# Attention in an adaLN block: value products in smaller groups, the mask added by VectorE, equal unit widths

## The chip, the cores and the metric

The kernel runs on one core of a Trainium2 chip. The metric is the device time of one execution in microseconds (us). The profile comes from one more execution, recorded with the hardware profiler; its engines are TensorE (PE for matmuls, PEld for weight loads), VectorE (DVE), ScalarE (ACT), GpSimd (POOL) and SyncE (SP).

## The reference

One transformer block on 2048 tokens of width 256, all in float32:

```python
h = layernorm(x) * (1 + ca) + sa
norm_q, norm_kv = rmsnorm(h @ W_cq), rmsnorm(h @ W_ckv)          # ranks 128 and 64
query = concat(norm_q @ W_dq_nope, rope(norm_q @ W_dq_rope))     # 16 heads of 128 + 64
key = concat(norm_kv @ W_dk_nope, rope(h @ W_krope) / 16)
scores = where(causal, query @ key.T / sqrt(192), -1e9)
out = (softmax(scores) @ (norm_kv @ W_dv)) @ W_o
x = x + ga * out
x = x + gb * ffn(layernorm(x) * (1 + cb) + sb)                   # quantized gate, up, down; 704 hidden
```

The weights around the attention are absorbed: per head a query row has 128 numbers (64 against the latent `norm_kv`, 64 rotated), keys are shared by all heads, and the attention sums the 64-wide latent rows `vals` themselves.

## The kernel before, in words

`prepare` normalizes the input and makes keys (`k_hi`, `k_lo`), query latents (`nq_hi`, `nq_lo`) and `vals`. `attend` runs the 16 heads. `last_layers` does the output projection and the feed-forward part.

In `attend` a head has 16 query tiles of 128 rows (`NT`). Tile i sees i + 1 key blocks of 128, cut into units of at most four blocks (`UNITS`; 40 units a head, `NU`). Before, a tile's units are full (512 keys) but for its last one. A unit goes through these stages:

- `score` (PE, L783 to L797): three float32r matmuls into one of five score banks (`sbank`); the last unit of each tile also has the causal mask added by a bfloat16 matmul of an identity with the mask (L796).
- `maximum` (DVE, L853 to L865): row maximum of the unit; after a tile's last unit the maximum over its units, negated (L864).
- `exponentials` (ACT, L931 to L938): exponentials into `prob` with the row sum. A tile's first one waits for the maximum over all its units.
- transposes (PE, L825): one per block, into a work bank (`wbank`, three in all). The unit is then moved to the probability buffer `pt` by ACT if its number is even (`move_even`, L953), by DVE if it is odd (`move_odd`, L873).
- `values` (PE, L799 to L815): per chunk of four tiles (512 query columns) one product for each key block, alternating between partitions 0 to 63 and 64 to 127 of a work bank. The lower and upper half are added afterwards: ACT copies the upper rows out (`low_rows`, L945), DVE adds the lower ones (`take_outputs`, L881), which frees the bank.

The product with a full block covers 512 columns; the four blocks on the diagonal cover 512, 384, 256 and 128. The half of the array that each uses is chosen by

```python
half = j % 2 if j < full + 2 else (j + 1) % 2
```

Each head also projects the next head's queries in four chunks (`project`, L776; `QP_AFTER`), which ACT takes from a work bank and POOL rotates and splits (`parts`). POOL then multiplies the head's outputs by the reciprocal sums, which pass through memory in SP's DMAs.

The three work banks are used in rotation by transposed units ("t"), value products ("o") and query projections ("q"); `bank_order` writes the order out, and before a use PE waits until the use three places earlier has been taken (`bank_free`). The order of all work is written out by step v: at step v PE runs the value products of `PV_BEFORE[v]`, transposes unit v, computes the scores of the units that `LEAD_S` brings due, and projects; DVE and ACT follow `LEAD_M` and `LEAD_E`. All queues are in order. Steps 6 to 45 make one head; units 40 to 45 are the first of the next head.

Of the kernel before, what the change touches and what calls it, by code (L numbers as in the profile page):

```python
# [9 lines left out]
BF16 = mybir.dt.bfloat16  # L10
# [41 lines left out]
QP_AFTER = {9: 0, 17: 1, 26: 2, 38: 3}  # L52
DVE_CHUNKS = 2
PV_BEFORE = {7: 0, 23: 1, 34: 2, 42: 3}


def width(v):

    i = TILE_OF[v % NU]
    return min(CH, (i + 1) * P - (v % NU - FIRST[i]) * CH)  # L60


def chunk_of(v):

    return TILE_OF[v % NU] // TPC + NC * (v // NU)

# [47 lines left out]
BANK = {use: n % WBANKS for n, use in enumerate(USES)}  # L114
BEFORE = {use: USES[n - WBANKS] for n, use in enumerate(USES) if n >= WBANKS}
assert (NU + 2 * NC) % WBANKS == 0
assert all(USES[-k] == ("t", START + NU - k) for k in range(1, WBANKS + 1))


def adaln_block(nc, x, w_cq, q_scale, w_qn, w_qr, w_ckv, kv_scale, w_kn, w_v, w_kr, w_o,  # L120
                wq_gate, s_gate, wq_up, s_up, wq_down, s_down, cond, w_mod,
                ident_in, mask_in, cos_q, sin_q, cos_k, sin_k, out):
    rl_dram = nc.dram_tensor("rl_scratch", [S], F32).ap()
    ot_dram = nc.dram_tensor("ot_scratch", [NH * KVR, S], F32).ap()

    with ExitStack() as whole:
        def alloc(ctx, name, shape, dt):
            return ctx.enter_context(nc.sbuf_tensor(name, shape, dt))

# [5 lines left out]
        identb = alloc(whole, "identb", [P, P], BF16)  # L135
        maskb = alloc(whole, "maskb", [P, P], BF16)
# [36 lines left out]
        att.close()  # L173
        last_layers(nc, g, alloc)


def prepare(nc, g, alloc):
# [4 lines left out]
    ident, identb, maskb, mod, eps, kvs = (g[k] for k in ("ident", "identb", "maskb", "mod", "eps", "kvs"))  # L182
# [4 lines left out]
    with ExitStack() as ctx:  # L187
# [45 lines left out]
        mk32 = sb("mk32", [P, P])  # L233
# [23 lines left out]
        consts_ready = sem("consts_ready")  # L257
# [48 lines left out]
        def _(sp):  # L306
            sp.dma_start(ident[:, :], ident_in).then_inc(s_small, 16)
            sp.dma_start(mk32[:, :], mask_in).then_inc(s_small, 16)
# [49 lines left out]
        def _(dve):  # L358
# [9 lines left out]
            did(dve.tensor_copy(identb[:, :], ident[:, :]))  # L368
            did(dve.tensor_copy(maskb[:, :], mk32[:, :]), consts_ready)
# [286 lines left out]
def attend(nc, g, alloc):  # L656
# [4 lines left out]
    ident, identb, maskb = g["ident"], g["identb"], g["maskb"]  # L661
# [3 lines left out]
    with ExitStack() as ctx:  # L665
# [18 lines left out]
        pt = [sb(f"pt{b}", [P, n, CH]) for b, n in ((0, 12), (1, 16))]  # L684
# [13 lines left out]
        scored = sem("scored")  # L698
        unit_max = sem("unit_max")
# [15 lines left out]
        def transposed(v):  # L715

            i, n = TILE_OF[v % NU], width(v) // P
            j0, r = (v % NU - FIRST[i]) * TPC, i % TPC
            return pt[(i // TPC) % 2][:, j0:j0 + n, r * P:(r + 1) * P]
# [5 lines left out]
        parked = pt[0][:, TPC:12, :]  # L725
# [21 lines left out]
        def outputs(c):  # L747
            return wbank[BANK[("o", c)]]
# [14 lines left out]
        def _(pe):  # L763
            def bank_free(h, use, last=False):

                kind, n = BEFORE[use]
                if last and (kind == "q" or kind == "t" and n >= NU):
                    return
                if kind == "t":
                    wait_moved(pe, h, n)  # L770
                elif kind == "q":
                    pe.wait_ge(q_taken, after(h, NC, NC + n + 1))
                else:
                    pe.wait_ge(o_taken, after(h, NC, 1 + n + 1))
# [8 lines left out]
            def score(h, v):  # L783
# [7 lines left out]
                b, k0 = sbank[u % SBANKS], (u - FIRST[i]) * CH  # L791
# [7 lines left out]
            def values(h, c, at_end=False):  # L799

                last = FIRST[TPC * c + 3] + UNITS[TPC * c + 3] - 1
                kind, n = BEFORE[("o", c)]
                if kind == "t" and not (at_end and n >= NU):
                    last = max(last, n)
                else:
                    bank_free(h, ("o", c), at_end)
# [45 lines left out]
        def _(dve):  # L852
            def maximum(h, v):  # L853
# [3 lines left out]
                dve.wait_ge(scored, after(h, NU, v + 1))  # L857
                if UNITS[i] == 1:
# [8 lines left out]
            def move_odd(h, v):  # L867
# [3 lines left out]
                if starts_chunk(v) or starts_chunk(v - 1):  # L871
                    dve.wait_ge(pv_done, after(h, NC, chunk_of(v) + 1))
                dve.tensor_copy(transposed(v), turned_bank(v)).then_inc(odd_moved, 1)  # L873

            def take_outputs(h, c):
                dve.wait_ge(on_ready, after(h, NC, c + 1))
                dve.wait_ge(tmp_ready, after(h, NC, c + 1))
                q0 = low_from(c)
                if q0:
                    dve.tensor_copy(oraw[:, c * CH:c * CH + q0], outputs(c)[0:KVR, 0:q0])  # L880
                dve.tensor_tensor(oraw[:, c * CH + q0:(c + 1) * CH], outputs(c)[0:KVR, q0:CH], tmp[:, q0:CH],  # L881
                                  ALU.add).then_inc(o_taken, 1)

            def step(h, v, last=False):
# [19 lines left out]
                if v >= START and v in PV_BEFORE:  # L904
                    take_outputs(h, PV_BEFORE[v])
# [18 lines left out]
            for c in range(NC - 2, NC):  # L924
                cols = slice(c * CH, (c + 1) * CH)
                dve.wait_ge(o_taken, NC * (NH - 1) + 1 + c + 1)
# [3 lines left out]
        def _(act):  # L930
# [9 lines left out]
            def low_rows(h, c):  # L940

                act.wait_ge(pv_done, after(h, NC, 2 + c + 1))
                act.wait_ge(o_taken, after(h, NC, 1 + c))
                q0 = low_from(c)
                act.activation(tmp[:, q0:CH], outputs(c)[KVR:P, q0:CH], ACT.Copy).then_inc(tmp_ready, 1)  # L945

            def move_even(h, v):
# [3 lines left out]
                if starts_chunk(v) or starts_chunk(v - 1):  # L951
                    act.wait_ge(pv_done, after(h, NC, chunk_of(v) + 1))
                act.activation(transposed(v), turned_bank(v), ACT.Copy).then_inc(even_moved, 1)  # L953

            def step(h, v, last=False):
# [7 lines left out]
                if v >= START and v in PV_BEFORE:  # L963
                    low_rows(h, PV_BEFORE[v])
# [3 lines left out]
            for c in range(NC):  # L968
                act.wait_ge(qp_done, c + 1)
                act.activation(first_y[c][:, :], wbank[c % WBANKS][:, :], ACT.Copy).then_inc(q_taken, 1)  # L970
# [11 lines left out]
        def _(pool):  # L982
# [15 lines left out]
            def norm_outputs(h, chunks):  # L998
                pool.wait_ge(rb_loaded, after(h, 16, 16))
                for c in chunks:  # L1000
                    cols = slice(c * CH, (c + 1) * CH)
                    pool.wait_ge(o_taken, after(h, NC, 1 + c + 1))
# [474 lines left out]
```

## Time and profile before

| | |
|---|---|
| median of 3 runs | 1256.25 us (1255.05 to 1257.87) |
| the profiled execution: time, span | 1256.34 us, 1254.6 us |
| PE busy | 1180.7 us, 94% of the span |
| DVE, ACT, POOL busy | 775.0, 730.0, 589.2 us (62, 58, 47%) |
| granted TensorE clock, mean | 0.974 |

The heads take from about 86 us to 1076 us of the span. Durations of PE instructions in the profile include their way through the array, so they overlap; what a matmul costs the next one is read from start to start.

### The profile page before, as it was taken

The numbers are of one execution on the slowest core, as the hardware profiler recorded it, in microseconds if no ns is written. First come the engines' busy times: TensorE is split into PE (matmuls) and PEld (weight loads), VectorE is DVE, ScalarE is ACT, GpSimd is POOL, SyncE is SP. The second block draws the span as 40 slices with busy tenths as digits, with TensorE's granted clock in tenths as the row PEclk, the third lists the DMA queues.
The fourth block names the chain that finished last, engine by engine and source line by source line (L and its number), as shares of the span: only waits on it lengthen the run. The fifth ranks groups of instructions, "written<-read, shape, count | busy, mean of one in ns | idle before, by whom it ended". The sixth has DMA issues, their size and how long they took to land. (4 is left out here: it accounts for less than half of the span.)

```text
span 1254.6 us, 22182 instructions
## 1 busy us (share of the span) xinstructions
PE 1180.7 (94%) x6874; PEld 867.9 (69%) x6874; DVE 775.0 (62%) x1671; ACT 730.0 (58%) x1888; POOL 589.2 (47%) x511
## 2 busy tenths in 40 slices
PE   5859999999999999999999999999999999599997
PEld 5737676767676767676767676767777776387886
DVE  3887565657575757575757575656566565466664
ACT  2637575757575757575757575756666666254221
POOL 2537474656565565655656474746565540100000
PEclk8879999999999999999999999999999999799999
DMA  9220010000000000000010101010101010550000
GB/s 264 68 70 1 2 33 15 19 17 17 17 17 17 17 17 17 17 17 21 13 30 4 34 0 34 0 34 0 34 0 34 0 34 1 179 191 1 18 17 33
DMA packets 23161, 42.36 MB, mean 34 GB/s; under 512 B 5920, under 2 KB 15776, under 8 KB 20704
## 3 DMA queue, kind: packets, MB, share of 16 engines
q1 hardware_dynamic: 22496, 39.16, 11.7%
q0 software_dynamic: 640, 2.88, 0.8%
q8 instruction: 14, 0.23, 0.1%
q14 instruction: 11, 0.09, 0.0%
HBM read 31.42 MB, written 10.62 MB: 34 GB/s over the span
## 5 line engine op out<-in xcount | busy, mean ns | idle before, releaser
L861 DVE TENSOR_REDUCE mx<-scores 128x1 f32<-128x512 f32 (+2 forms) x576 | 350.2, 619 | 161.6 <-PE scores L797 155.0
L937 ACT ACTIVATE prob<-scores,nm 128x512 f32<-128x512 f32 (+3 forms) x640 | 395.6, 626 | 88.2 <-DVE nm L864 78.1
L825 PE MATMUL work<-ident,prob 128*128 128x128 f32 x2176 | 327.4, 276 | 11.9 <-ACT prob L937 6.9
L825 PEld LDWEIGHTS work<-ident,prob 128*128 128x128 f32 x2176 | 258.5, 141 | 73.4 <-issue 19.2
L953 ACT ACTIVATE pt<-work 128x512 f32<-128x512 f32 (+2 forms) x320 | 179.3, 560 | 202.6 <-PE work L825 200.7
L793 PE MATMUL scores<-k_hi,q_hi 128*128 128x512 f32 (+3 forms) x640 | 273.5, 427 | 9.4 <-DVE q_lo L745 6.4
L797 PE MATMUL scores<-k_hi,q_lo 128*128 128x512 f32 (+3 forms) x640 | 253.3, 396 | 0.0
L813 PE MATMUL work<-pt,vals 128*64 128x512 f32 (+3 forms) x1280 | 247.8, 533 | 0.9 <-DVE pt L873 0.9
L733 POOL TENSOR_TENSOR yc<-y,cosr 64x512 f32<-64x512 f32 x60 | 77.0, 1283 | 336.7 <-ACT y L962 336.7
L794 PE MATMUL scores<-k_lo,q_hi 128*128 128x512 f32 (+3 forms) x640 | 233.8, 365 | 0.0
L813 PEld LDWEIGHTS work<-pt,vals 128*64 128x64 f32 x1280 | 100.9, 136 | 143.6 <-issue 130.7
L873 DVE COPY pt<-work 128x512 f32<-128x512 f32 (+3 forms) x320 | 184.2, 576 | 16.8 <-PE work L825 16.3
L793 PEld LDWEIGHTS scores<-k_hi,q_hi 128*128 128x128 f32 x640 | 121.8, 190 | 25.2 <-DVE q_lo L745 7.6
L797 PEld LDWEIGHTS scores<-k_hi,q_lo 128*128 128x128 f32 x640 | 124.1, 194 | 16.4
L937 ACT ACTIVATION_READ_ACCUMULATOR prob<-scores,nm 128x1 f32 x640 | 132.5, 207 | 0.0
L794 PEld LDWEIGHTS scores<-k_lo,q_hi 128*128 128x128 f32 x640 | 122.9, 192 | 3.7
L881 DVE TENSOR_TENSOR oraw<-work,tmp 64x384 f32<-64x384 f32 (+1 forms) x64 | 41.3, 645 | 116.3 <-ACT tmp L945 116.3
L1003 POOL TENSOR_TENSOR sinr<-oraw,cosr 64x512 f32<-64x512 f32 x62 | 78.7, 1298 | 70.6 <-DMA cosr<-rl_scratch 70.6
L745 POOL TENSOR_TENSOR q_lo<-y,q_hi 128x512 fp32r<-128x512 f32 x60 | 76.8, 1279 | 4.7
L735 POOL TENSOR_TENSOR ys<-y,sinr 32x512 f32<-32x512 f32 x60 | 76.6, 1277 | 4.7
L741 POOL TENSOR_TENSOR q_hi<-y,zeros 128x512 fp32r<-128x512 f32 x60 | 76.6, 1276 | 4.7
L737 POOL TENSOR_TENSOR ys<-y,sinr 32x512 f32<-32x512 f32 x60 | 76.5, 1275 | 4.7
(202 smaller groups left out, 1257.0 us busy)
## 6 DMA issues: line engine op xcount, KB each, us to landing
cosr<-rl_scratch SPq DMA_DIRECT2D x16, 512.0 KB, 4.7
ot_scratch<-sinr SPq DMA_DIRECT2D x16, 512.0 KB, 4.2
ot<-ot_scratch SPq DMA_DIRECT2D x16, 512.0 KB, 8.8
xs<-in_L_attn_x_dram SPq DMA_DIRECT2D x4, 512.0 KB, 14.7
xn<-in_L_attn_W_o_dram SPq DMA_DIRECT2D x1, 2048.0 KB, 8.3
x<-in_L_attn_x_dram SPq DMA_DIRECT2D x1, 2048.0 KB, 13.0
out_dram<-res SPq DMA_DIRECT2D x4, 512.0 KB, 2.9
z<-in_L_attn_W_dq_nope_dram POOLq DMA_DIRECT2D x1, 1024.0 KB, 7.2
```

What stands on the lines that cost most here:

```text
L733: eng.tensor_tensor(yc[rot, :], y[rot, :], cosr[rot, cols], ALU.mult).then_inc(chain, 1)
L745: eng.tensor_tensor(q_lo[:, cols], y[:, :], q_hi[:, cols].bitcast(F32), ALU.subtract).then_inc(q_ready, 1)
L793: pe.matmul(b[:, 0:n], q_hi[:, q], k_hi[:, k], start=True, stop=False)
L794: pe.matmul(b[:, 0:n], q_hi[:, q], k_lo[:, k], start=False, stop=False)
L797: pe.matmul(b[:, 0:n], q_lo[:, q], k_hi[:, k], start=False, stop=True).then_inc(scored, 1)
L813: ins = pe.matmul(outputs(c)[half * KVR:(half + 1) * KVR, q0:CH], vals[:, j, :], pt[c % 2][:, j, q0:CH], start=(j < 2), stop=(j >= full + 2))
L825: ins = pe.transpose(wbank[BANK[("t", v)]][:, k * P:(k + 1) * P], prob[:, v % SBANKS, k * P:(k + 1) * P], ident[:, :])
L861: dve.tensor_reduce(mx[:, i, k:k + 1], b, AX_X, ALU.max).then_inc(unit_max, 1)
L873: dve.tensor_copy(transposed(v), turned_bank(v)).then_inc(odd_moved, 1)
L937: act.activation(prob[:, v % SBANKS, 0:n], sbank[v % SBANKS][:, 0:n], ACT.Exp, bias=nm[:, i:i + 1], accum_out=lsum[:, i, k:k + 1]).then_in ...
L953: act.activation(transposed(v), turned_bank(v), ACT.Copy).then_inc(even_moved, 1)
L1003: pool.tensor_tensor(on[:, cols], oraw[:, cols], rb[:, cols], ALU.mult).then_inc(on_ready, 1)
```

## The change

- The mask is no longer a matmul. DVE adds it, 128 columns in place in the score bank, ahead of the last unit's maximum (`maximum`), and waits for its own addition.
- The blocks of a tile are spread evenly over its units (`blocks_of`): a tile of 9 blocks has units of 3, 3, 3 blocks where it had 4, 4, 1.
- Value products run for groups of 4, 3, 3, 2, 2, 2 tiles (`GROUPS`), six a head where there were four. The half of the array is always j % 2. The probability buffers are flat, 30 and 32 blocks of 128 columns, and a group's part is viewed with rows of its own width.
- Of the three work banks two rotate among the transposed units, and the third holds value products and query projections alone.
- The first head's queries are projected into score banks, and PE waits until ACT has taken all four before the first score. `parked` is a buffer of its own.
- The steps of the value products, projections and leads are set anew.

```diff
-LEAD_S = {1: [6], 2: [7, 6], 3: [5, 5, 5], 4: [7, 6, 6, 7]}
-LEAD_M = {1: [5], 2: [6, 6], 3: [5, 6, 5], 4: [7, 6, 6, 6]}
-LEAD_E = {1: [3], 2: [4, 3], 3: [2, 3, 3], 4: [3, 4, 3, 4]}
-MAXIMA_LAST = {3: [1, 2], 4: [1]}
+LEAD_S = {1: [6], 2: [7, 4], 3: [5, 6, 6], 4: [6, 6, 6, 7]}
+LEAD_M = {1: [5], 2: [6, 6], 3: [5, 6, 5], 4: [6, 6, 6, 5]}
+LEAD_E = {1: [3], 2: [4, 2], 3: [1, 3, 3], 4: [3, 4, 2, 4]}
+MAXIMA_LAST = {3: [1], 4: [1, 3]}
-QP_AFTER = {9: 0, 17: 1, 26: 2, 38: 3}
+QP_AFTER = {9: 0, 18: 1, 25: 2, 38: 3}
-PV_BEFORE = {7: 0, 23: 1, 34: 2, 42: 3}
+GROUPS = [(0, 4), (4, 3), (7, 3), (10, 2), (12, 2), (14, 2)]
+PV_BEFORE = {7: 0, 13: 1, 23: 2, 30: 3, 35: 4, 41: 5}
+LOW_AT = {7: 0, 13: 1, 23: 2, 30: 3, 35: 4, 41: 5}
+TAKE_AT = {7: 0, 12: 1, 23: 2, 30: 3, 35: 4, 41: 5}
+PT_COLS = [max((t + n) * n for t, n in GROUPS[b::2]) * P for b in range(2)]
+def blocks_of(i):
+    each, more = divmod(i + 1, UNITS[i])
+    return [each + (k < more) for k in range(UNITS[i])]
...
-BANK = {use: n % WBANKS for n, use in enumerate(USES)}
-BEFORE = {use: USES[n - WBANKS] for n, use in enumerate(USES) if n >= WBANKS}
+TURNED = [use for use in USES if use[0] == "t"]
+OTHERS = [use for use in USES if use[0] != "t" and use[1] >= 0]
+BANK = {use: n % (WBANKS - 1) for n, use in enumerate(TURNED)} | {use: WBANKS - 1 for use in OTHERS}
+BEFORE = {use: TURNED[n - WBANKS + 1] for n, use in enumerate(TURNED) if n >= WBANKS - 1}
+BEFORE |= {use: OTHERS[n - 1] for n, use in enumerate(OTHERS) if n}
...
-                if u == FIRST[i] + UNITS[i] - 1:
-                    pe.matmul(b[:, n - P:n], identb[:, :], maskb[:, :], start=False, stop=False)
...
-                full = TPC * c
-                for j in range(full + TPC):
+                full, tiles = GROUPS[n]
+                for j in range(full + tiles):
                     q0 = max(0, j - full) * P
-                    half = j % 2 if j < full + 2 else (j + 1) % 2
-                    ins = pe.matmul(outputs(c)[half * KVR:(half + 1) * KVR, q0:CH], vals[:, j, :],
-                                    pt[c % 2][:, j, q0:CH], start=(j < 2), stop=(j >= full + 2))
+                    ins = pe.matmul(outputs(n)[j % 2 * KVR:(j % 2 + 1) * KVR, q0:tiles * P], vals[:, j, :],
+                                    probs(n)[:, j, q0:tiles * P], start=(j < 2), stop=(j >= full + tiles - 2))
...
             for c in range(NC):
-                if c >= WBANKS:
-                    pe.wait_ge(q_taken, c - WBANKS + 1)
-                project(wbank[c % WBANKS], c, wq_hi[:, 0, :], wq_lo[:, 0, :])
+                project(sbank[c], c, wq_hi[:, 0, :], wq_lo[:, 0, :])
+            pe.wait_ge(q_taken, NC)
...
                 dve.wait_ge(scored, after(h, NU, v + 1))
+                if k == UNITS[i] - 1:
+                    dve.tensor_tensor(b[:, n - P:n], b[:, n - P:n], mask[:, :], ALU.add).then_inc(masked, 1)
+                    dve.wait_ge(masked, after(h, NT, i + 1 + NT * (v // NU)))
...
-                q0 = low_from(c)
+                q0, to = low_from(n), oraw[:, group_cols(n)]
                 if q0:
-                    dve.tensor_copy(oraw[:, c * CH:c * CH + q0], outputs(c)[0:KVR, 0:q0])
-                dve.tensor_tensor(oraw[:, c * CH + q0:(c + 1) * CH], outputs(c)[0:KVR, q0:CH], tmp[:, q0:CH],
-                                  ALU.add).then_inc(o_taken, 1)
+                    dve.tensor_copy(to[:, 0:q0], outputs(n)[0:KVR, 0:q0])
+                cols = slice(q0, GROUPS[n][1] * P)
+                dve.tensor_tensor(to[:, cols], outputs(n)[0:KVR, cols], tmp[:, cols], ALU.add).then_inc(o_taken, 1)
```

## Rows read from the trace of the kernel before

**Rows 1.** The page, busy tenths in 40 slices
```profile
PE   5859999999999999999999999999999999599997
PEclk8879999999999999999999999999999999799999
```

**Rows 2.** Busy time by engine over one head (us, with instruction counts)
```profile
506.41:567.68 61.27, 60.43 (x365) 43.15 (x365) 37.87 (x82) 39.76 (x108) 36.13 (x31) 1.00 0.07 17
```

**Rows 3.** Groups by line and form, PE
```profile
L796 PE MATMUL scores<-maskb,identb 128*128 128x128 bf16 x256 | 59.2, 231 | 0.0
```

**Rows 4.** Timeline of PE, 504 to 513 us
```profile
504.39 0.39 PE L797 MATMUL scores<-k_hi,q_lo 128*128 128x512 f32 x1
504.62 0.60 PE L825 MATMUL work<-ident,prob 128*128 128x128 f32 x4
...
505.53 0.23 PE L796 MATMUL scores<-maskb,identb 128*128 128x128 bf16 x1
505.57 0.48 PE L797 MATMUL scores<-k_hi,q_lo 128*128 128x512 f32 x1
505.88 0.60 PE L825 MATMUL work<-ident,prob 128*128 128x128 f32 x4
...
511.63 0.27 PE L794 MATMUL scores<-k_lo,q_hi 128*128 128x128 f32 x1
511.74 0.23 PE L796 MATMUL scores<-maskb,identb 128*128 128x128 bf16 x1
511.78 0.31 PE L797 MATMUL scores<-k_hi,q_lo 128*128 128x128 f32 x1
511.93 0.52 PE L825 MATMUL work<-ident,prob 128*128 128x128 f32 x3
...
512.94 0.34 PE L794 MATMUL scores<-k_lo,q_hi 128*128 128x384 f32 x1
513.12 0.23 PE L796 MATMUL scores<-maskb,identb 128*128 128x128 bf16 x1
```

**Rows 5.** Timeline of PE, two groups of value products
```profile
506.41 4.73 PE L813 MATMUL work<-pt,vals 128*64 128x512 f32 x24
511.07 0.66 PE L825 MATMUL work<-ident,prob 128*128 128x128 f32 x4
...
532.92 1.30 PE L813 MATMUL work<-pt,vals 128*64 128x512 f32 x8
534.15 0.87 PE L825 MATMUL work<-ident,prob 128*128 128x128 f32 x6
```

**Rows 6.** Timeline of PE and DVE, the waits of one head
```profile
513.92 0.63 PE L825 MATMUL work<-ident,prob 128*128 128x128 f32 x4 [0.34 <-ACT prob L937]
...
513.09 0.68 DVE L881 TENSOR_TENSOR oraw<-work,tmp 64x512 f32<-64x512 f32 x1 [0.67 <-ACT tmp L945]
...
528.90 0.63 PE L825 MATMUL work<-ident,prob 128*128 128x128 f32 x4 [0.29 <-DVE oraw L881]
...
561.82 0.44 PE L793 MATMUL scores<-k_hi,q_hi 128*128 128x384 f32 x1 [0.20 <-ACT prob L937]
```

**Rows 7.** Timeline of PE and DVE, units 11 to 13
```profile
538.61 1.47 PE L825 MATMUL work<-ident,prob 128*128 128x128 f32 x12
...
539.49 1.41 DVE L873 COPY pt<-work 128x512 f32<-128x512 f32 x2
```

**Rows 8.** Groups by line and form, DVE; last: durations of one line
```profile
L881 DVE TENSOR_TENSOR oraw<-work,tmp 64x384 f32<-64x384 f32 x16 | 8.7, 541 | 0.0
L880 DVE COPY oraw<-work 64x128 f32<-64x128 f32 x16 | 4.4, 273 | 0.0
...
L733 DVE TENSOR_TENSOR yc<-pt,cosr x1: 1648/1648/1648, 86.4 to 86.4; 64x512 f32<-64x512 f32 x1
```

**Rows 9.** Timeline of the last head: PE and DVE
```profile
1055.19 0.48 PE L797 MATMUL scores<-k_hi,q_lo 128*128 128x512 f32 x1
...
1067.92 0.16 DVE L898 TENSOR_REDUCE l<-lsum 128x4 f32<-128x16 f32 x1
```

More of the change, by code:

```diff
@@ L40, with group_of, first_in_group, group_units @@
 WBANKS = 3
-LEAD_S = {1: [6], 2: [7, 6], 3: [5, 5, 5], 4: [7, 6, 6, 7]}
-LEAD_M = {1: [5], 2: [6, 6], 3: [5, 6, 5], 4: [7, 6, 6, 6]}
-LEAD_E = {1: [3], 2: [4, 3], 3: [2, 3, 3], 4: [3, 4, 3, 4]}
-MAXIMA_LAST = {3: [1, 2], 4: [1]}
+LEAD_S = {1: [6], 2: [7, 4], 3: [5, 6, 6], 4: [6, 6, 6, 7]}
+LEAD_M = {1: [5], 2: [6, 6], 3: [5, 6, 5], 4: [6, 6, 6, 5]}
+LEAD_E = {1: [3], 2: [4, 2], 3: [1, 3, 3], 4: [3, 4, 2, 4]}
+MAXIMA_LAST = {3: [1], 4: [1, 3]}
 assert NU % SBANKS == 0
 START = 6
-QP_AFTER = {9: 0, 17: 1, 26: 2, 38: 3}
+QP_AFTER = {9: 0, 18: 1, 25: 2, 38: 3}
 DVE_CHUNKS = 2
-PV_BEFORE = {7: 0, 23: 1, 34: 2, 42: 3}
+GROUPS = [(0, 4), (4, 3), (7, 3), (10, 2), (12, 2), (14, 2)]
+NG = len(GROUPS)
+PV_BEFORE = {7: 0, 13: 1, 23: 2, 30: 3, 35: 4, 41: 5}
+LOW_AT = {7: 0, 13: 1, 23: 2, 30: 3, 35: 4, 41: 5}
+TAKE_AT = {7: 0, 12: 1, 23: 2, 30: 3, 35: 4, 41: 5}
+PT_COLS = [max((t + n) * n for t, n in GROUPS[b::2]) * P for b in range(2)]
+assert NG % 2 == 0
+def blocks_of(i):
+    each, more = divmod(i + 1, UNITS[i])
+    return [each + (k < more) for k in range(UNITS[i])]
+BLOCKS = [n for i in range(NT) for n in blocks_of(i)]
+BLOCK0 = [sum(blocks_of(i)[:k]) for i in range(NT) for k in range(UNITS[i])]
 def width(v):
-    i = TILE_OF[v % NU]
-    return min(CH, (i + 1) * P - (v % NU - FIRST[i]) * CH)
+    return BLOCKS[v % NU] * P
 def chunk_of(v):
     return TILE_OF[v % NU] // TPC + NC * (v // NU)
+def group_of(v):
+    return next(n for n, (t, k) in enumerate(GROUPS) if t <= TILE_OF[v % NU] < t + k) + NG * (v // NU)
+def first_in_group(v):
+    t = GROUPS[group_of(v) % NG][0]
+    return v % NU - FIRST[t] < 2
+def group_units(n):
+    t, k = GROUPS[n]
+    return FIRST[t], FIRST[t + k - 1] + UNITS[t + k - 1] - 1
+def group_cols(n):
+    t, k = GROUPS[n]
+    return slice(t * P, (t + k) * P)
+def group_behind(c):
+    return next(n for n, (t, k) in enumerate(GROUPS) if t + k >= TPC * (c + 1))
+def chunk_behind(n):
+    t, k = GROUPS[n]
+    return (t + k - 1) // TPC
 def starts_chunk(v):
@@ L113 @@
 USES = bank_order()
-BANK = {use: n % WBANKS for n, use in enumerate(USES)}
-BEFORE = {use: USES[n - WBANKS] for n, use in enumerate(USES) if n >= WBANKS}
-assert (NU + 2 * NC) % WBANKS == 0
-assert all(USES[-k] == ("t", START + NU - k) for k in range(1, WBANKS + 1))
+TURNED = [use for use in USES if use[0] == "t"]
[3 more added lines that the diff above has]
+BEFORE |= {use: OTHERS[n - 1] for n, use in enumerate(OTHERS) if n}
+BEFORE[OTHERS[0]] = ("o", -1)
+assert NU % (WBANKS - 1) == 0 and OTHERS[0][0] == "o" and OTHERS[-1] == ("o", NG - 1) and WBANKS == 3
 def adaln_block(nc, x, w_cq, q_scale, w_qn, w_qr, w_ckv, kv_scale, w_kn, w_v, w_kr, w_o,
@@ L134, in adaln_block @@
         ident = alloc(whole, "ident", [P, P], F32)
-        identb = alloc(whole, "identb", [P, P], BF16)
-        maskb = alloc(whole, "maskb", [P, P], BF16)
+        mask = alloc(whole, "mask", [P, P], F32)
         mod = alloc(whole, "mod", [P, 12], F32)
@@ L181, in prepare @@
                        "w_mod", "ident_in", "mask_in", "cos_k", "sin_k"))
-    ident, identb, maskb, mod, eps, kvs = (g[k] for k in ("ident", "identb", "maskb", "mod", "eps", "kvs"))
+    ident, mask, mod, eps, kvs = (g[k] for k in ("ident", "mask", "mod", "eps", "kvs"))
     SA, CA = g["SA"], g["CA"]
@@ L660, in attend @@
     wq_hi, wq_lo, lsum = g["wq_hi"], g["wq_lo"], g["lsum"]
[L661 removed]
+    ident, mask = g["ident"], g["mask"]
     cosr, sinr, s_rot, rl_dram, ot_dram = g["cosr"], g["sinr"], g["s_rot"], g["rl_dram"], g["ot_dram"]
@@ L683, in attend @@
         prob = sb("prob", [P, SBANKS, CH])
-        pt = [sb(f"pt{b}", [P, n, CH]) for b, n in ((0, 12), (1, 16))]
+        pt = [sb(f"pt{b}", [P, PT_COLS[b]]) for b in range(2)]
+        parked = sb("parked", [P, NC + 1, CH])
         mx = sb("mx", [P, NT, 4])
@@ L698, in attend @@
         scored = sem("scored")
+        masked = sem("masked")
         unit_max = sem("unit_max")
@@ L764, in bank_free @@
             def bank_free(h, use, last=False):
+                if use not in BEFORE:
+                    return
                 kind, n = BEFORE[use]
-                if last and (kind == "q" or kind == "t" and n >= NU):
+                if last and kind == "t" and n >= NU:
+                    return
+                if last and kind == "q":
+                    earlier = [m for k, m in OTHERS[:OTHERS.index(use)] if k == "o"]
+                    if earlier:
+                        pe.wait_ge(o_taken, after(h, NG, 1 + earlier[-1] + 1))
                     return
@@ L773, in bank_free @@
                 else:
-                    pe.wait_ge(o_taken, after(h, NC, 1 + n + 1))
+                    pe.wait_ge(o_taken, after(h, NG, 1 + n + 1))
             def project(b, c, wh_hi=wh_hi, wh_lo=wh_lo):
@@ L938, in exponentials, with low_rows @@
                                accum_out=lsum[:, i, k:k + 1]).then_inc(exp_done, 1)
[L940 to L945, printed above, removed]
+            def low_rows(h, n):
+                act.wait_ge(pv_done, after(h, NG, 2 + n + 1))
+                act.wait_ge(o_taken, after(h, NG, 1 + n))
+                cols = slice(low_from(n), GROUPS[n][1] * P)
+                act.activation(tmp[:, cols], outputs(n)[KVR:P, cols], ACT.Copy).then_inc(tmp_ready, 1)
             def move_even(h, v):
```

59 lines of the change are left out of this document (26 added, 33 removed).

## The prediction

> **What bounds the kernel now.** I read the page's slices first: PE is busy nine tenths or more from about 100 us to 1060 us, at the full granted clock, 2.4 GHz [rows 1]. These are the 16 heads, and all that the change touches lies in them. Next the busy times over one head, from the first value product of one chunk to the same product a head later: 61.27 us, of which PE is busy 60.43, DVE 37.87, ACT 39.76 and POOL 36.13 [rows 2]. So in this stretch PE sets the pace, and the other three have a third of their time free. A saving on PE is worth its full size there, and work moved to DVE costs nothing unless PE comes to wait for it.
>
> How much a PE instruction takes must not be read from the groups by line. The mask matmul has a mean of 231 ns and 59.2 us in all [rows 3], but these durations overlap. From start to start in the timeline, a 512-wide score matmul holds PE for 0.23 us, a 384-wide one for 0.18, a 128-wide one for 0.11 [rows 4]. A mask matmul hands on after 0.04 us, but the score matmul behind it takes 0.31 us instead of 0.23 (512 wide) or 0.15 instead of 0.11 (128 wide) [rows 4].
>
> Then the waits of one head. PE waits three times by the timeline [rows 6]; the rest of the 61.27 us is PE work end to end.
>
> **The change, part by part, per head.**
>
> *Mask off PE.* 16 masks. Each takes 0.04 us and slows the next matmul by 0.08, or by 0.04 in the four tiles whose last unit was 128 wide. 12 x 0.12 + 4 x 0.08 = 1.76 us saved on PE.
>
> *Equal widths.* Before: 28 units of 4 blocks, 4 each of 3, 2 and 1. After: 20 of 4, 17 of 3, 2 of 2, 1 of 1. With 0.23, 0.18, 0.12 (an estimate between its neighbours) and 0.11 us a pass, the sum goes from 8.08 to 8.01. Times three passes that is 0.2 us saved; a hundredth more or less on a pass moves it by 0.25. The number of units is the same, so maxima, exponentials and moves keep their number and their sum of columns.
>
> *Value products.* The columns are the same, 136 blocks of 128. A group of 12 blocks takes 4.66 us to the next transposes, the group of four diagonal blocks 1.23 [rows 5]. The two array halves work at once, and each matmul is two passes in the trace (24 for 12 blocks). Per half the groups differ by 2688 - 640 = 2048 columns and by 3.43 us, so a column costs 2 x 0.837 ns on its half, and a group costs 640 x 2 x 0.837 = 1.07 us plus 0.16 for start and end. Before, both halves had equal sums: 640 in each diagonal, 8704 columns a head. With j % 2 the longer half of the six groups has 768, 1280, 1792, 1536, 1792 and 2048 columns, 9216 in all. 512 x 2 x 0.837 = 0.86 us lost, as the transposes behind a group use the whole array. If they could begin beside the longer half, nothing would be lost; no row shows a ragged end, and I take the full price. Two more groups cost two more starts and ends: 0.16 plus about 0.09 on the way in (0.53 us from the four transposes to the first product, against 4 x 0.11) [rows 4, 5, 7], so 0.5 us.
>
> There are 23 more products (63 against 40), each narrower. What one costs beyond its columns is bounded below by nothing and above by putting all of the 0.16 us on the four matmul passes of each half: 0.04 x 23 = 0.92 us. Since a start and an end are seen to exist, I take nothing.
>
> The Trainium skill's page "TensorEngine Tiling (Array Packing)", section "Instruction Overhead", says that each matmul carries about 60 cycles of overhead, which speaks against narrower products. At 2.4 GHz an estimate by that page is 25 ns for each of 46 more passes, 1.15 us a head or 18 us in all. By the slope between the two groups above it would not show.
>
> *PE so far:* -1.76 - 0.2 + 0.86 + 0.5 = -0.60 us a head.
>
> *A bank of its own.* Two of the three waits belong to the rotation of three banks. Unit 36 is transposed into the bank that the value group of step 34 had: PE is held until DVE's addition (513.09, 0.68 us) is done, and starts at 513.92. Unit 44 has the bank of the last group: 528.90, put down to that addition [rows 6]. Both groups stand at even steps, where ACT first moves a unit. The bracketed idle is 0.34 and 0.29 us, but a modelled end lies about 0.17 behind the real one (0.48 against 0.31 for a masked 512-wide matmul [rows 4]), so they cost 0.5 and 0.46. With the bank apart they go: -0.97 us. In its place the next query projection or group waits for that addition, two steps or more later, which the PE work between covers (over 2 us at the tightest, step 7 to 9).
>
> *Two banks for transposes.* Now unit v needs the move of unit v - 2. Before, units 11, 12 and 13 were transposed in one run from 538.61 to 540.08, while the move of unit 11 began at 539.49 and lasted about 0.7 [rows 7]. Two banks in that order would have held unit 13 by 0.7 us. I find four such places in a head, this being the longest, so at most 2.8 us. In the new order a group of value products stands ahead of unit 13, and nearly every other pair has a score of 0.5 to 1.4 us or a group in between. Behind the wait on PE stand the scores, behind these DVE's maxima.
>
> *The mask on DVE.* One 128-column addition in a score bank. The nearest rows are an addition of 384 columns from a bank, 541 ns, and a copy of 128, 273 ns [rows 8]; I take 0.28 us. The bound below is nothing; above, an addition that met POOL's took 1648 ns for 512 columns, 0.41 for 128 by share and 0.65 if the fixed part is stretched too [rows 8]. 16 x 0.28 = 4.5 us, so DVE goes to 42 of 60 us. It lies on the chain from a tile's last score to its first exponential: 0.28 + 0.69 + 0.16 on DVE, then ACT. Behind it on DVE stand the next maximum and the odd move, for which PE's transposes wait. I followed the new order step by step with these durations: most exponentials come 0.3 to 2 us early; unit 28's comes late for the score of unit 33 at step 27 (by 0.3 to 0.7), and small waits of about 0.2 remain at two other steps. The old third wait, 0.20 in brackets [rows 6], may go. Net I take +0.5 us a head of new waits, between -0.4 and +2.8.
>
> *Start and end.* The score banks for the first projections remove no wait that lasts: the first score waits for DVE's split queries anyhow. In the last head the time from the last score to the last sum of exponentials is 12.7 us [rows 9], with a value group of 12 blocks and the bank wait in it. After, the group there is shorter, but two more groups have been done earlier. I put the two against each other, with 3 us either way.
>
> *Sum.* -0.60 - 0.97 + 0.5 = -1.07 us a head, times 16 = -17.1 us. The profiled execution took 1256.34 us (span 1254.6), within 0.1 us of the median of the runs, 1256.25. Forecast: 1239 us.
>
> **The rivals.**
>
> *Only the arithmetic:* the new waits eat the two old ones. -0.60 x 16 = -9.6, so 1247 us. For it speaks that queues in order give back slack that looks free.
>
> *No waits at all:* -0.60 - 0.97 - 0.4 = -1.97, so 1225 us. Value groups at six places spread PE's long stretches better. Against it: the place at step 27.
>
> *The chain through DVE decides (slower):* the masked addition takes 0.65 us, and the two banks pass every late odd move on to PE. The two-bank price is up to 2.8 us and the dearer mask adds 0.37 at the eight tiles with three or four units, 3.0: together up to 5.8 us against 1.57 gained, +4.2 us or +68 us at the worst. At half of this, 2.9 - 1.57 = +1.33 a head, 1278 us. It decides from 1.57 us of new waits a head on. Against it: DVE has 23 us free in a head, and additions that read a bank with POOL at work took their usual time [rows 8].
>
> *Narrow products cost a fixed time:* with the upper bound of 0.92 us a head, +14.7 on the forecast, 1254 us: no change. The rule of the page named above belongs here, and would give 1257.
>
> **How the numbers follow.** Forecast 0.56, only the arithmetic 0.15, no waits 0.09, DVE's chain 0.12, narrow products 0.08. The predicted time is that of the first. The range leaves out the lower part of "no waits" and the upper part of the DVE case: 1225 to 1262. The forecast's own range is 1231 to 1247. A change of 0.2% (2.5 us) is about what a measurement of this kernel can tell from none. Faster: forecast, arithmetic, no waits, less a little where the arithmetic runs thin, 0.78. Within 0.2%: narrow products and a light DVE case, 0.09. Slower: 0.13.
>
> **What would show it.** The head's period falls from 61.27 to about 60.2 us. No bfloat16 matmul stands between score matmuls, and each pass hands on after 0.23 or 0.18 us. The longest value group takes about 3.4 us plus 0.16, the first 1.3 plus 0.16. No wait of PE's transposes names DVE's addition of outputs; the waits left name exponentials or moves. DVE's masked addition has a mean near 0.28 us. Wrong would be: transposes that wait for moves at many steps, a masked addition of 0.5 us or more, or value groups longer than their longer half.

## The result, and the profile after

The changed kernel takes 1222.37 us (median of 4 runs, 1221.59 to 1224.23), the kernel before 1256.23 beside it (4 runs, 1255.05 to 1257.87): ratio 0.9732, 95% interval 0.9715 to 0.9749. That is 33.9 us, twice the forecast gain of 17, and 2.6 us below the range.

From the page of the changed kernel, the engines' totals, PE's busy slices and the granted clock:

```profile
PE 1156.9 (95%) x7354; PEld 908.9 (74%) x7354; DVE 853.8 (70%) x1957; ACT 740.7 (61%) x1920; POOL 589.0 (48%) x511
PE   4859999999999999999999999999999999599997
PEclk8779999999999999999999999999999999799999
```

The slices have the shape of [rows 1], and the clock is full through the heads, as before. So the gain is one of the heads' length. The busy times by engine over one head, with the same ends as in [rows 2]:

```profile
507.40:566.44 59.04, 59.04 (x395) 45.81 (x395) 42.85 (x100) 40.41 (x111) 36.15 (x31) 1.00 0.08 18
```

A head has fallen from 61.27 to 59.05 us (mean period over 13 heads: 59.05, row 59.04), by 2.21. PE is now busy in all of it; DVE has gone from 37.87 to 42.85. From the transposes of unit 6 in the first head to those in the last lie 15 periods, 33.15 of the 33.46 us by which the span has shrunk (1254.56 to 1221.10); the start and the last head together give the other 0.3.

The waits of PE between 100 and 1030 us, from the view of waits (us in total, times, longest), first the kernel before, then the changed one:

```profile
PE work L825 <- ACT prob L937: 5.1, 15, 0.3
PE work L825 <- DVE oraw L881: 4.4, 15, 0.3
PE scores L793 <- ACT prob L937: 2.9, 14, 0.2
```

```profile
PE scores L852 <- ACT prob L991: 0.7, 1, 0.7
```

All three waits of [rows 6] are gone, and this view shows nothing that recurs in their place. (The one of 0.7 us occurs once.) Modelled ends hide short waits, though, so I also took the time from each matmul's start to the next one's, its hand-over. What exceeds the usual, over all runs, for the same kind and width of matmul between the same kinds of neighbours is a wait, counted from 0.04 us up. By hand-overs the kernel before waits 1.63 us a head: 0.50 and 0.45 ahead of the transposes of units 36 and 44, 0.45 ahead of a score at step 28, and 0.23 in three small places. The changed one waits 0.24, all at one place. (Counted without regard to the matmul ahead, the slower pass behind a set of transposes, 512.04 to 512.36 below, goes in as a wait, and the sums are 1.72 and 0.36; an expectation below has the latter.) The place is step 27; in PE's timeline it stands at 545.89, under passes of the same kind that don't wait, at 511.80:

```profile
511.80 0.49 PE L877 MATMUL work<-ident,prob 128*128 128x128 f32 x3
512.04 0.48 PE L852 MATMUL scores<-k_hi,q_hi 128*128 128x512 f32 x1
512.36 0.40 PE L853 MATMUL scores<-k_lo,q_hi 128*128 128x512 f32 x1
...
545.65 0.40 PE L854 MATMUL scores<-k_hi,q_lo 128*128 128x512 f32 x1
545.89 0.49 PE L877 MATMUL work<-ident,prob 128*128 128x128 f32 x3
546.38 0.51 PE L852 MATMUL scores<-k_hi,q_hi 128*128 128x512 f32 x1
```

Three transposes hand on after 0.24 us at 511.80 and after 0.49 at 545.89. The score held there is that of unit 33, which needs the exponential of unit 28: the place that the prediction names. No brackets stand there, which is why the view of waits of PE has no row for it. The weight load of that score has them, and ACT's timeline has the exponential:

```profile
546.38 0.19 PEld L852 LDWEIGHTS scores<-k_hi,q_hi 128*128 128x128 f32 x1 [0.23 <-ACT prob L991]
...
545.55 0.68 ACT L991 ACTIVATE prob<-scores,nm 128x512 f32<-128x512 f32 x1
```

The value products, in PE's timeline (the last group of one head, then the first and second of the next; start, time, passes):

```profile
507.40 3.67 PE L865 MATMUL work<-pt,vals 128*64 128x256 f32 x32
511.00 0.44 PE L877 MATMUL work<-ident,prob 128*128 128x128 f32 x2
...
517.20 1.50 PE L865 MATMUL work<-pt,vals 128*64 128x512 f32 x8
518.63 0.98 PE L877 MATMUL work<-ident,prob 128*128 128x128 f32 x7
...
524.08 2.37 PE L865 MATMUL work<-pt,vals 128*64 128x384 f32 x14
526.38 0.55 PE L877 MATMUL work<-ident,prob 128*128 128x128 f32 x3
```

From start to the next transposes, the means over the heads are 1.435, 2.298, 3.157, 2.735, 3.167 and 3.598 us, 16.39 in all against 15.21 before (the four groups of which [rows 5] shows two). And DVE's masked addition, in the groups by line and form:

```profile
L910 DVE TENSOR_TENSOR scores<-scores,mask 128x128 f32<-128x128 f32 x256 | 74.0, 289 | 4.1 <-PE scores L854 4.0
```

289 ns, against 280 in the forecast.

### The profile page after: what moved, and what is told of

Same layout as the page of the kernel before. It is cut to its first block and busy times, and to the rows that moved or that the text cites. A ratio compares the mean times of both kernels' runs of the same rounds, so it can differ in the third digit from the quotient of the medians.

```text
span 1221.1 us, 24102 instructions
## 1 busy us (share of the span) xinstructions
PE 1156.9 (95%) x7354; PEld 908.9 (74%) x7354; DVE 853.8 (70%) x1957; ACT 740.7 (61%) x1920; POOL 589.0 (48%) x511
## 5 line engine op out<-in xcount | busy, mean ns | idle before, releaser
L915 DVE TENSOR_REDUCE mx<-scores 128x1 f32<-128x512 f32 (+1 forms) x576 | 348.9, 619 | 72.7 <-PE scores L854 62.4
L927 DVE COPY pt<-work 128x384 f32<-128x384 f32 (+2 forms) x320 | 193.7, 605 | 141.5 <-PE work L877 140.9
L852 PE MATMUL scores<-k_hi,q_hi 128*128 128x512 f32 (+3 forms) x640 | 269.2, 421 | 8.8 <-DVE q_lo L797 7.9
L865 PE MATMUL work<-pt,vals 128*64 128x256 f32 (+3 forms) x2016 | 268.8, 401 | 0.9 <-DVE pt L927 0.9
L854 PE MATMUL scores<-k_hi,q_lo 128*128 128x512 f32 (+3 forms) x640 | 232.7, 364 | 0.0
L865 PEld LDWEIGHTS work<-pt,vals 128*64 128x64 f32 x2016 | 142.3, 137 | 109.1 <-issue 64.3
L1007 ACT ACTIVATE pt<-work 128x512 f32<-128x512 f32 (+2 forms) x320 | 170.9, 534 | 61.9 <-PE work L877 58.8
L999 ACT ACTIVATE tmp<-work 64x384 f32<-64x384 f32 (+1 forms) x96 | 41.6, 434 | 126.2 <-PE work L865 125.8
L791 POOL TENSOR_TENSOR y<-yc,ys 64x512 f32<-64x512 f32 x60 | 76.8, 1280 | 4.7
L787 POOL TENSOR_TENSOR ys<-y,sinr 32x512 f32<-32x512 f32 x60 | 76.6, 1276 | 4.7
```

The source lines that it names most:

```text
L852: pe.matmul(b[:, 0:n], q_hi[:, q], k_hi[:, k], start=True, stop=False)
L865: ins = pe.matmul(outputs(n)[j % 2 * KVR:(j % 2 + 1) * KVR, q0:tiles * P], vals[:, j, :], probs(n)[:, j, q0:tiles * P], start=(j < 2), sto ...
L915: dve.tensor_reduce(mx[:, i, k:k + 1], b, AX_X, ALU.max).then_inc(unit_max, 1)
```

## Experiments

Theory and rival differ in what became of PE's waits. I had counted single places; the other reading is that the parts of the change work only together. So I did single parts on the kernel before, and undid single parts in the changed kernel. All ratios are to the kernel before, run on the same chip (medians 1256.70 to 1257.08).

### The mask on VectorE alone

The kernel before, with its steps, banks, widths and four groups; only the mask moves:

```diff
-                if u == FIRST[i] + UNITS[i] - 1:
-                    pe.matmul(b[:, n - P:n], identb[:, :], maskb[:, :], start=False, stop=False)
...
+                if k == UNITS[i] - 1:
+                    dve.tensor_tensor(b[:, n - P:n], b[:, n - P:n], mask[:, :], ALU.add).then_inc(masked, 1)
+                    dve.wait_ge(masked, after(h, NT, i + 1 + NT * (v // NU)))
```

> The kernel before with one part of the change alone: DVE adds the mask, PE no longer does; banks, groups, widths and steps are those of before. Theory (PE sets the pace and DVE's slack hides the addition): 1.76 us a head less, 28 us in all, about 1228 us. Rival (the addition lengthens the chain from a tile's last score to its first exponential, and PE waits): under half of it, 1242 us or more, with more waits of PE on exponentials.

Measured: 1257.34, ratio 1.0003 (0.9993 to 1.0013). Nothing is gained; a head takes 61.44 us. The theory that DVE's slack hides the addition falls. By the forecast's price PE has 1.76 us less to do in a head, and the head is 0.17 longer, so the waits grew by 1.9; by hand-overs they are 3.5 a head against 1.63. The waits of this kernel (its three largest groups in the view):

```profile
PE work L821 <- ACT prob L936: 10.0, 15, 0.7
PE work L821 <- DVE oraw L880: 6.3, 15, 0.4
PE scores L791 <- ACT prob L936: 5.9, 30, 0.2
```

One place shows plainly how a saving becomes a wait. PE and DVE in the timeline, the value group of step 34 and what follows:

```profile
507.57 4.73 PE L809 MATMUL work<-pt,vals 128*64 128x512 f32 x24
...
514.07 0.34 PE L793 MATMUL scores<-k_hi,q_lo 128*128 128x384 f32 x1
515.08 0.63 PE L821 MATMUL work<-ident,prob 128*128 128x128 f32 x4 [0.67 <-ACT prob L936]
```

```profile
514.25 0.68 DVE L880 TENSOR_TENSOR oraw<-work,tmp 64x512 f32<-64x512 f32 x1 [0.41 <-ACT tmp L944]
```

Counted from the group's start, the last score matmul starts at 6.50 us. Before, it came 0.04 behind the mask at 513.12 [rows 4], so at 6.75 after 506.41 [rows 5]. DVE's addition starts at 6.68 in both, and the transposes of unit 36 at 7.51 in both (513.92 - 506.41 [rows 6], 515.08 - 507.57 here). The time of this place is set from the end of the group, through ACT's copy and DVE's addition, for which unit 36's bank waits. What PE saves ahead of it, it waits. The brackets name ACT's exponentials, in both kernels, though it is the later addition that ends it.

### The banks alone

The kernel before, with the bank assignment of the change: two banks in turn for transposes, the third for query projections and outputs. The first head's projections go into score banks with it, as in the change, which touches the start alone.

```diff
-BANK = {use: n % WBANKS for n, use in enumerate(USES)}
+TURNED = [use for use in USES if use[0] == "t"]
+OTHERS = [use for use in USES if use[0] != "t" and use[1] >= 0]
+BANK = {use: n % (WBANKS - 1) for n, use in enumerate(TURNED)} | {use: WBANKS - 1 for use in OTHERS}
...
```

> The kernel before with the banks alone: two rotate among the transposed units, the third holds value products and query projections. Mask on PE, four groups and the steps of before. Theory (the gain on waits is not the bank's alone, the new steps are needed): the two waits for DVE's addition go (0.96 us a head), but units are transposed before the move of the unit two back at four places, up to 0.7 us each, about 1.7 us in all: net +0.7 us a head, about 1268 us. Rival (the bank of its own is what removed the waits): -0.96 us a head, 1241 us.

Measured: 1277.74, ratio 1.0161 (1.0144 to 1.0178); a head takes 62.61 us. The theory has the sign, and the loss is larger than it said. Its waits:

```profile
PE work L831 <- DVE pt L878: 21.8, 44, 0.7
PE scores L803 <- ACT prob L942: 3.0, 15, 0.2
```

The additions of outputs are gone from the list. In their place stand DVE's moves of odd units, three a head in this view; by hand-overs PE waits 2.9 us a head, 2.0 of it ahead of three units (0.83, 0.57 and 0.58) whose bank an odd unit holds. In the old order of steps, two banks cost more than the waits for the additions.

### The mask added twice

The changed kernel; the second addition leaves masked scores masked, but doubles DVE's new work.

```diff
...
+                    dve.tensor_tensor(b[:, n - P:n], b[:, n - P:n], mask[:, :], ALU.add).then_inc(masked, 1)
+                    dve.wait_ge(masked, after(h, 2 * NT, 2 * (i + NT * (v // NU)) + 2))
```

> The changed kernel with the mask added twice (the second addition changes no probability: it makes the masked scores still lower). 0.28 us more at 16 tiles a head on DVE and on the chain to the exponentials. Theory (DVE's free third hides it): at most 0.3 us a head, 1222 to 1227 us. Rival (the chain through DVE is close to the bound): 1 us a head or more, 1238 us and up.

Measured: 1253.13, ratio 0.9965 (0.9951 to 0.9979), 30.8 us over the changed kernel. A head takes 60.84 us. Of 16 x 0.289 = 4.6 us more on DVE, 1.79 come out at the end, though DVE is busy only 47.5 of 60.84 us. So DVE's free time is not slack where the mask stands. The waits:

```profile
PE scores L852 <- ACT prob L993: 9.9, 32, 0.4
PE work L865 <- DVE pt L929: 8.7, 15, 0.6
```

### Value products with the halves evened

The changed kernel, with the choice of array half of the kernel before where it evens the halves (the first two groups):

```diff
...
+                    half = j % 2 if tiles == 2 or full % 2 or j < full + 2 else (j + 1) % 2
...
```

> The changed kernel with the halves of the array evened out on the diagonals of the first two groups (longer half 640 instead of 768 columns, and 1152 instead of 1280). Theory (a group lasts as long as its longer half): 2 x 128 x 2 x 0.833 ns = 0.43 us a head, 6.8 us in all, about 1215.5 us. Rival (the ragged end is filled or hidden in waits): no change, 1222 us.

Measured: 1217.01, ratio 0.968 (0.9664 to 0.9696); a head takes 58.67 us, 0.39 less than after the change. The first group goes from 1.435 to 1.228 us, the second from 2.298 to 2.092: 0.207 and 0.206 for 128 columns less on the longer half. A group lasts as long as its longer half.

### The mask back on TensorE

The changed kernel, with the bfloat16 mask matmul of before in place of DVE's addition.

```diff
+                if u == FIRST[i] + UNITS[i] - 1:
+                    pe.matmul(b[:, n - P:n], identb[:, :], maskb[:, :], start=False, stop=False)
...
-                if k == UNITS[i] - 1:
-                    dve.tensor_tensor(b[:, n - P:n], b[:, n - P:n], mask[:, :], ALU.add).then_inc(masked, 1)
-                    dve.wait_ge(masked, after(h, NT, i + 1 + NT * (v // NU)))
```

> The changed kernel with the mask back on PE as a matmul; all else, the new steps too, as changed. Theory (in the changed kernel PE hardly waits, 0.36 us a head, so what PE is given it pays in full): +1.76 us a head, less 0.36 if the last wait goes with DVE's addition: +1.4 to +1.76, 1245 to 1250 us. Rival (the addition on DVE is paid in waits here as it was with the steps of before): under +0.5 us a head, 1230 us or less.

Measured: 1253.46, ratio 0.9975 (0.9963 to 0.9986), 31.1 us over the changed kernel. A head takes 61.05 us, 2.0 more, with the same one wait of 0.24 as the changed kernel's. Here the mask costs what it takes on PE. In PE's timeline the mask hands on after 0.05 us and the pass behind it after 0.32:

```profile
545.12 0.23 PE L860 MATMUL scores<-maskb,identb 128*128 128x128 bf16 x1
545.17 0.48 PE L861 MATMUL scores<-k_hi,q_lo 128*128 128x512 f32 x1
545.49 0.60 PE L884 MATMUL work<-ident,prob 128*128 128x128 f32 x4
```

### The old leads in the changed kernel

How many steps ahead each unit's score, maximum and exponential are issued, as in the kernel before:

```diff
-LEAD_S = {1: [6], 2: [7, 4], 3: [5, 6, 6], 4: [6, 6, 6, 7]}
-LEAD_M = {1: [5], 2: [6, 6], 3: [5, 6, 5], 4: [6, 6, 6, 5]}
-LEAD_E = {1: [3], 2: [4, 2], 3: [1, 3, 3], 4: [3, 4, 2, 4]}
-MAXIMA_LAST = {3: [1], 4: [1, 3]}
+LEAD_S = {1: [6], 2: [7, 6], 3: [5, 5, 5], 4: [7, 6, 6, 7]}
+LEAD_M = {1: [5], 2: [6, 6], 3: [5, 6, 5], 4: [7, 6, 6, 6]}
+LEAD_E = {1: [3], 2: [4, 3], 3: [2, 3, 3], 4: [3, 4, 3, 4]}
+MAXIMA_LAST = {3: [1, 2], 4: [1]}
```

> The changed kernel with the leads of before (LEAD_S, LEAD_M, LEAD_E, MAXIMA_LAST); groups, their steps, banks, widths and the mask as changed. Theory (the new leads are what makes room for DVE's addition and the two banks): waits of 1 us a head or more come back, 1238 us and up. Rival (the places of the six value groups make the room, whatever the leads): under 0.3 us a head, up to 1227 us.

Measured: 1267.39, ratio 1.0084 (1.0067 to 1.0101), 45 us over the changed kernel and slower than the kernel before. A head takes 61.91 us. All its waits in the view are for DVE's odd moves; by hand-overs they come to some 3.0 us a head:

```profile
PE work L877 <- DVE pt L927: 20.7, 45, 0.8
PE work L865 <- DVE pt L927: 16.4, 15, 1.1
```

### Equal widths alone

The kernel before, with the unit widths of the change:

```diff
...
+    each, more = divmod(i + 1, UNITS[i])
+    return [each + (k < more) for k in range(UNITS[i])]
...
```

> The kernel before with equal unit widths alone. Theory (PE's sum of passes falls by 0.2 to 0.5 us a head and the waits stay): 1248 to 1253 us. Rival (with the leads of before the other order of widths brings waits): 1256 us or more.

Measured: 1250.67, ratio 0.995 (0.9933 to 0.9966); a head takes 60.96 us, 0.31 less. The waits don't quite stay: by hand-overs they are 1.46 a head, 0.17 less, as the one at step 28 has fallen from 0.45 to 0.22. So 0.14 is left for the passes.

### Four groups in the changed kernel

Groups of four tiles at odd steps near the old ones; the buffers of the first projections are laid into a probability buffer, which those groups make room for.

```diff
-GROUPS = [(0, 4), (4, 3), (7, 3), (10, 2), (12, 2), (14, 2)]
-PV_BEFORE = {7: 0, 13: 1, 23: 2, 30: 3, 35: 4, 41: 5}
+GROUPS = [(0, 4), (4, 4), (8, 4), (12, 4)]
+PV_BEFORE = {7: 0, 23: 1, 35: 2, 43: 3}
...
```

> The changed kernel with four groups of four tiles again, at steps 7, 23, 35 and 43 (halves j % 2, a bank of their own, new leads). On PE alone this is 1.2 us a head less: two starts and ends fewer, and a longer half of 8704 + 4 x 128 columns, as many as with six groups. Counted so only the starts and ends are saved, 0.5 us a head. Theory (six groups at spread steps give ACT and DVE time in the long stretches between; four do not): waits of 1 to 3 us a head, 1230 to 1262 us. Rival (the leads alone keep waits away): -0.5 us a head, 1214 us.

Measured: 1252.74, ratio 0.997 (0.9958 to 0.9981), 30.4 us over the changed kernel, although the four groups take 16.04 us a head and the six 16.39, and have two entries of 0.09 fewer. A head takes 61.10 us. Its waits:

```profile
PE work L877 <- DVE pt L927: 18.1, 16, 1.1
PE scores L852 <- ACT prob L991: 10.6, 15, 0.7
```

The first is unit 13, which has its bank from unit 11, with no group ahead of it any more.

### Both halves equal in every group

The changed kernel with the evened halves, and in the four groups where the halves differ by 128 columns one product is cut, so that a 64-column piece runs on the other half:

```diff
...
+                    if j == full + full % 2 and (tiles == 2 or full % 2):
+                        parts.append((j, 1 - half, to - P // 2, to))
+                        to -= P // 2
...
```

> The changed kernel with both halves of the array equally long in every group: the first two as in the run with even halves, and in the other four a piece of 64 columns of one diagonal product goes to the other half. Theory (a group lasts as long as its longer half, a piece costs its columns): another 4 x 64 x 2 x 0.833 ns = 0.43 us a head beyond that run, so 0.82 in all, about 1210 us. Rival (narrow pieces cost a fixed time, or shorter groups uncover waits): 1215 us or more.

Measured: 1210.44 (5 runs, 1210.03 to 1211.07), ratio 0.9631 (0.9617 to 0.9645). It is faster than both kernels; a head takes 58.30 us. The third to sixth groups take 3.067, 2.645, 3.077 and 3.508 us, 0.090 less each. The window of a head, and the third group in PE's timeline:

```profile
502.65:560.95 58.30, 58.30 (x404) 46.24 (x403) 42.84 (x100) 40.49 (x111) 36.22 (x31) 1.00 0.08 18
...
532.73 3.14 PE L872 MATMUL work<-pt,vals 128*64 128x384 f32 x22
535.79 0.66 PE L885 MATMUL work<-ident,prob 128*128 128x128 f32 x4
```

### The second group two steps later

The changed kernel, with the group of tiles 4 to 6 at step 15, so that unit 13 is transposed ahead of it; the steps at which ACT and DVE take its outputs move with it:

```diff
-PV_BEFORE = {7: 0, 13: 1, 23: 2, 30: 3, 35: 4, 41: 5}
+PV_BEFORE = {7: 0, 15: 1, 23: 2, 30: 3, 35: 4, 41: 5}
...
```

> The changed kernel with the second value group two steps later, at 15 instead of 13. Theory (that group hides the move of unit 11 from unit 13, since units 11, 12 and 13 are transposed in one run with two banks): a wait of about 1.2 us a head at unit 13, 1238 to 1243 us. Rival (the place of a group matters little): up to 1228 us.

Measured: 1245.66, ratio 0.9909 (0.9894 to 0.9925), 23.3 us over the changed kernel for the place of one group. A head takes 60.50 us. PE and DVE in the timeline at unit 13:

```profile
533.27 0.93 PE L877 MATMUL work<-ident,prob 128*128 128x128 f32 x7
535.42 0.52 PE L877 MATMUL work<-ident,prob 128*128 128x128 f32 x3 [1.22 <-ACT prob L991]
```

```profile
533.47 0.30 DVE L910 TENSOR_TENSOR scores<-scores,mask 128x128 f32<-128x128 f32 x1
533.81 0.56 DVE L915 TENSOR_REDUCE mx<-scores 128x1 f32<-128x384 f32 x1
534.40 0.16 DVE L918 TENSOR_REDUCE nm<-mx 128x1 f32<-128x3 f32 x1
534.58 0.69 DVE L927 COPY pt<-work 128x512 f32<-128x512 f32 x1
```

Unit 11's move stands on DVE behind a masked addition, a maximum and its closing reduction, and ends at 535.27; unit 13's transposes begin 0.15 later. The wait is for the move, whatever the brackets name.

### The new leads in the kernel before, without and with the mask on VectorE

The first is the kernel before with the leads of the change. The second adds the mask on DVE; both keep the old banks, widths and four groups.

> The kernel before with the new leads alone (LEAD_S, LEAD_M, LEAD_E, MAXIMA_LAST); mask on PE, three banks in rotation, four groups, old widths. Theory (leads pay only together with the banks and the groups' places; the two waits for DVE's addition stay): between -0.4 and +0.5 us a head, 1249 to 1264 us. Rival (the leads removed the waits): -1.3 us a head, 1235 us.

> The kernel before with the mask on DVE and the new leads; three banks in rotation, four groups, old widths. With the old leads the mask on DVE brought nothing (2.0 us a head saved on PE, as many in waits). Theory (the four long groups and the rotation keep the waits, whatever the leads): 1245 to 1260 us. Rival (the leads are what makes room for the addition): 1.3 us a head less or more, 1235 us or less.

Measured: 1259.34, ratio 1.0025 (1.0015 to 1.0035), and 1252.58, ratio 0.9966 (0.9956 to 0.9976); a head takes 61.42 and 61.17 us. Against the same leads without it, the mask on DVE is worth 6.8 us here, still far from the 28 us that PE's 1.76 a head would be. By hand-overs the new leads alone take away the wait at step 28 (0.45), but one at step 31 grows from 0.11 to 0.54, and those ahead of units 36 and 44 stay. The waits of the second:

```profile
PE scores L791 <- ACT prob L936: 14.9, 30, 0.7
PE work L821 <- ACT prob L936: 10.0, 15, 0.7
PE work L821 <- DVE oraw L880: 6.1, 15, 0.4
```

## Why the prediction fell short

Four of the runs make a square, the mask against all the rest of the change:

| | mask on PE | mask on DVE |
| --- | --- | --- |
| steps, banks, groups, widths of before | 1256.2 | 1257.3 |
| those of the change | 1253.5 | 1222.4 |

Either side alone gives nothing to 3 us; both give 34. The prediction added the parts, each at its own price. The direction was right, and so were most prices; what failed is the price of the waits, which no single part of the change sets.

Term by term, us a head:

| term | forecast | measured | from |
| --- | --- | --- | --- |
| mask off PE | -1.76 | -2.00 | mask back in the changed kernel |
| equal widths | -0.20 | -0.14 | widths alone, 0.31 without the 0.17 of waits |
| value products, two more groups | +1.36 | +1.36 | 16.39 - 15.21, two entries of 0.09 |
| old waits gone, new ones | -0.47 | -1.39 | hand-overs, 1.63 to 0.24 |
| sum | -1.07 | -2.17 | period: -2.21 |

0.04 us of the period stay unassigned.

**Mask off PE.** The mechanism was right, a hand-over of 0.04 and a slower pass behind. The size was off mainly because I priced it at the old widths: there, 4 of the 16 masks stand ahead of a 128-wide pass, which loses 0.03 by hand-overs; with equal widths it is one, and 15 x 0.12 + 0.07 = 1.87 of the 2.00 are accounted for.

**Equal widths.** Near the forecast, but not for its reason alone. A 384-wide pass takes 0.17 us, not 0.18 (516.24, 516.41 and 516.58 in PE's timeline below), and there are 51 of them where 12 were, which by itself would save more. Against that, a pass behind transposes or behind a mask loses 0.08 to 0.09 us if it is 256 wide or more and 0.03 if it is 128 wide (by hand-overs), and with the mask on PE, as in the run with the widths alone, only 2 such passes a head are 128 wide where 8 were.

```profile
516.24 0.34 PE L853 MATMUL scores<-k_lo,q_hi 128*128 128x384 f32 x1
516.41 0.34 PE L854 MATMUL scores<-k_hi,q_lo 128*128 128x384 f32 x1
516.58 0.34 PE L852 MATMUL scores<-k_hi,q_hi 128*128 128x384 f32 x1
```

**Value products.** Right, and the evened halves bear out that the 512 extra columns of the longer halves were a loss of their own. The products' count costs next to nothing. On one half a 512-wide pass takes 429 ns from start to start (kernel before) and a 256-wide one 216 (changed kernel), so each further column costs (429 - 216) / 256 = 0.832; I take 0.833. Over its longer half's columns at 2 x 0.833 ns, a group takes 0.155 us with 8 passes and 0.186 with 32, so about 2.6 ns for each further pass on a half. By that the rival "narrow products" falls. The Trainium skill's page "TensorEngine Tiling (Array Packing)", section "Instruction Overhead", says that each matmul carries about 60 cycles of overhead, by an estimate 25 ns at 2.4 GHz. The rows here don't show that.

**The waits: the step that failed.** It reads "Net I take +0.5 us a head of new waits". The two old waits for DVE's addition were sized rightly, 0.95 by hand-overs against 0.97, and they went. The wait at step 27 came, with 0.24 a little less than the 0.3 to 0.7 named. The "small waits of about 0.2" at two other steps didn't come. And the third old wait, which "may go" and stands in the sum at nothing, went and was no small one. It is the score at step 28; a head earlier than in [rows 6] its row is this, with the usual hand-over of four transposes below it (504.62 in [rows 4] to 504.98):

```profile
499.75 0.60 PE L825 MATMUL work<-ident,prob 128*128 128x128 f32 x4
500.55 0.44 PE L793 MATMUL scores<-k_hi,q_hi 128*128 128x384 f32 x1 [0.20 <-ACT prob L937]
...
504.98 0.48 PE L793 MATMUL scores<-k_hi,q_hi 128*128 128x512 f32 x1
```

The four transposes hand on after 0.80 us in place of 0.36, so it cost 0.45 and not the bracketed 0.20. Three small waits of 0.23 together went with it, where the forecast has "PE work end to end". So in place of +0.5 stands 0.24 - 0.45 - 0.23 = -0.44. This is 0.92 of the 1.14 us a head that the forecast lacked; the rest is the mask's. The rival "no waits at all", 1225 us, which I gave 9 in 100, came nearest; its argument, six groups spread PE's long stretches better, is what the four-group run (+30 us) and the group at step 15 (+23 us) show. Which part took the third wait away isn't shown: the widths alone halve it, and the leads alone move it to step 31.

**The chain through DVE.** It did not decide, but the forecast's reason against it, 23 us free on DVE in a head, was not what kept it off. With the mask on DVE in the old order it eats the whole saving; added twice it costs 1.79 us a head; with the old leads, four groups or one group two steps later, a head grows by 2.86, 2.05 and 1.45 us, in waits for odd moves and, with four groups, for exponentials. The bound of 2.8 us for two banks held, but it was no far end: such waits take 2.0 with the banks alone, and 1.9 with the old leads, where 1.1 more stands ahead of the last value group. What kept the chain off is the new order of steps, leads and groups together, as each of these runs shows. Which lead matters most was not tried, nor three banks in rotation in the changed kernel, where its 50 uses a head don't divide by three.

**Start and end.** Held against each other, as forecast: 0.3 us. The forecast counted 16 heads where 15 periods show; at its price that is 1 us.

## What to carry to other kernels

An in-order engine's free share is not slack: ask at which instruction its queue is late, and price the work put there by what stands behind it. When work leaves the engine that sets the pace, look at how each stretch ends. A stretch that ends in a wait timed by another engine gives the saving back as a longer wait, so buffers, the places of the long blocks and the leads have to be reset with the move, and a part tried alone can read as worthless: here the mask, the banks and the leads did. Where two halves of the array work side by side, count each half's columns, and even them.

## What the runs showed of the hardware that was not expected

- The two array halves run a group's passes almost apart: a 64-column piece shifted to the shorter half saved 90 of the 107 ns of its columns (64 x 2 x 0.833), so two more passes on the other half cost 17 ns at most.
- A change of kind costs a score pass some 0.09 us: a 512-wide pass hands on after 0.24 us behind its like, and after 0.32 behind transposes (512.04 to 512.36 in the changed kernel) or behind the bfloat16 mask (545.17 to 545.49 with the mask back on PE).
- A wait's bracket understates it and may name the wrong engine: the place at step 27 has no bracket on PE and costs 0.24 us, the one at step 28 before has 0.20 in brackets and cost 0.45, and unit 36's wait names an exponential where an addition ended it.
